# A state of 64 columns in place of block-diagonal tiles, quadrant products, and a causal mask in the factors' rows and diagonal blocks

## What was changed

The state tile holds 64 columns for each 128 partitions (two heads, one above the other) and no zeros. On odd tiles the two heads are swapped in the state, in B and C and in dt, so that four products of 64 rows by 64 columns fall on four different quadrants of TensorE's array for each pair of tiles. The output lies in two banks, even tiles in ps[4] and odd tiles in ps[5], where the new state's products lie too; so the state products wait for `y_ready`, and VectorE's state update waits for `y_filled` in every turn. VectorE's update is one instruction on 128 partitions, where it was two on 64. The causal mask is split: the block of rows 64 to 127 against columns 0 to 63 gets its value from four further rows of the factors Lsrc and Rsrc, and only the two diagonal blocks of 64 by 64 are added by products with the identity, behind the difference products. On the host the rows of Wb, Wc, Wdt, b_dt and log_a are reordered.

```diff
+        def y_tile(k, rows=slice(0, P)):
+
+            o = (k % 2) * 2 * P + (k // 2) * P
+            return ps[4 + k % 2][rows, o:o + P]
...
-        Sbd = sb("Sbd", [P, KC, P])
-        Sdc = sb("Sdc", [P, KC, P])
+        Sst = sb("Sst", [P, KC, STATE])
+        Sdc = sb("Sdc", [P, KC, STATE])
...
+            for half in range(2):
+
+                block = slice(64 * half + 2 * ROWS, 64 * half + 2 * ROWS + NG)
+                link(g.memset(Lsrc[64:128, :, block], 1.0))
+                link(g.memset(Rsrc[0:64, :, block], MASKED))
...
-                    g.tensor_tensor(Sdc[:, :, :], Sbd[:, :, :], dec[:, :, c:c + 1].broadcast_to([P, KC, P]),
+                    g.tensor_tensor(Sdc[:, :, :], Sst[:, :, :], dec[:, :, c:c + 1].broadcast_to([P, KC, STATE]),
                                     ALU.mult).then_inc(Sdc_ready, 1)
...
                 def state(c):
                     dve.wait_ge(s_filled, at(s_filled, b, c + 1))
                     if c:
-                        if c or later(b):
-                            dve.wait_ge(Sdc_ready, at(Sdc_ready, b, c))
-
-                        dve.wait_ge(y_filled, at(y_filled, b, c + 1))
-                    for hh in range(2):
-                        q = slice(64 * hh, 64 * hh + 64)
-                        src = ps[5][q, :].rearrange("p (k n) -> p k n", k=KC)[:, :, q]
-                        if c:
-                            ins = v.tensor_tensor(Sbd[q, :, q], src, Sdc[q, :, q], ALU.add)
-                        else:
-                            ins = v.tensor_copy(Sbd[q, :, q], src)
+                        dve.wait_ge(Sdc_ready, at(Sdc_ready, b, c))
+                    dve.wait_ge(y_filled, at(y_filled, b, c + 1))
+                    src = ps[5][:, 0:HALF // 2].rearrange("p (k n) -> p k n", k=KC)
+                    if c:
+                        ins = v.tensor_tensor(Sst[:, :, :], src, Sdc[:, :, :], ALU.add)
+                    else:
+                        ins = v.tensor_copy(Sst[:, :, :], src)
                     ins.then_inc(S_ready, 1)
...
-                        ins = v.scalar_tensor_tensor(s, s, cols_s[:, k, 5:6], ps[4][:, k * P:(k + 1) * P],
-                                                     ALU.mult, ALU.add)
+                        ins = v.scalar_tensor_tensor(s, s, cols_s[:, k, 5:6], y_tile(k), ALU.mult, ALU.add)
...
-                v.memset(Sbd[0:64, 0, 64:128], 0.0)
-                chS(dve, b, v.memset(Sbd[64:128, 0, 0:64], 0.0))
...
                     for k in range(KC):
-                        t_.matmul(ps[4][:, k * P:(k + 1) * P], Sbd[:, k, :], ECv[:, k, c * P:(c + 1) * P],
-                                  start=k == 0, stop=True, skip_group_check=k > 0)
+                        for r in range(2):
+                            q = slice(64 * r, 64 * r + 64)
+                            hh = (r + k) % 2
+                            t_.matmul(y_tile(k, slice(64 * hh, 64 * hh + 64)), Sst[q, k, :],
+                                      ECv[q, k, c * P:(c + 1) * P], start=k < 2, stop=True,
+                                      skip_group_check=k >= 2)
 
                 pe.wait_ge(Xd_ready, at(Xd_ready, b, c + 1))
                 pe.wait_ge(Mt_ready, at(Mt_ready, b, 2 * c + 2))
                 for h in range(HEADS):
                     k, hh = h // 2, h % 2
-                    ins = t_.matmul(ps[4][64 * hh:64 * hh + 64, k * P:(k + 1) * P],
+                    r = (hh + k) % 2
+                    ins = t_.matmul(y_tile(k, slice(64 * hh, 64 * hh + 64)),
                                     XB[:, c % 2, 0, h * STATE:(h + 1) * STATE],
-                                    Mt[:, c % 2, hh * HALF + k * P:hh * HALF + (k + 1) * P],
+                                    Mt[:, c % 2, r * HALF + k * P:r * HALF + (k + 1) * P],
                                     start=c == 0, stop=True, skip_group_check=c > 0)
                 ins.then_inc(y_filled, 1)
...
-                        t_.matmul(ps[s][:, :], identb[:, :], causal[:, :, :].rearrange("p a n -> p (a n)"),
+                        r = slice(64 * s, 64 * s + 64)
+                        t_.matmul(ps[s][:, :], Lw[r, c * P:(c + 1) * P], R8[r, :, c * P:(c + 1) * P],
                                   start=True, stop=False)
                     for s in range(2):
                         r = slice(64 * s, 64 * s + 64)
-                        t_.matmul(ps[s][:, :], Lw[r, c * P:(c + 1) * P], R8[r, :, c * P:(c + 1) * P],
-                                  start=False, stop=True).then_inc(cd_filled, 1)
+                        for d in (slice(0, 64), slice(64, 128)):
+                            ins = t_.matmul(ps[s][d, :].rearrange("p (a n) -> p a n", a=NG)[:, :, d],
+                                            identb[r, r], causal[r, :, r], start=False, stop=True)
+                        ins.then_inc(cd_filled, 1)
...
                     if c or later(b):
                         pe.wait_ge(S_ready, at(S_ready, b, c))
-                    for h in range(HEADS):
-                        r, o = slice(64 * (h % 2), 64 * (h % 2) + 64), slice(h * 64, h * 64 + 64)
-                        ins = t_.matmul(ps[5][r, o], XB[:, c % 2, 1, o], XB[:, c % 2, 0, o], start=True, stop=True)
+                        pe.wait_ge(y_ready, at(y_ready, b, c))
+                    for k in range(KC):
+                        for r in range(2):
+                            hh = (r + k) % 2
+                            o, x = k * P + 64 * r, k * P + 64 * hh
+                            ins = t_.matmul(ps[5][64 * r:64 * r + 64, k * STATE:(k + 1) * STATE],
+                                            XB[:, c % 2, 1, o:o + STATE], XB[:, c % 2, 0, x:x + STATE],
+                                            start=True, stop=True)
                     ins.then_inc(s_filled, 1)
...
+    heads = [2 * k + (r + k) % 2 for k in range(KC) for r in range(2)]
+    states = np.concatenate([np.arange(h * STATE, (h + 1) * STATE) for h in heads])
```

More of the change, by code:

```diff
@@ L44 @@
 SD_MOD, SD_MIX, SD_ALL = 11, 13, 17
-SP_ALL = 46
+SP_ALL = 48
 DT_FLOOR = 2.0 ** -60
-CHAINS = {"A": 4, "V": 9, "D": 7, "S": 4, "G": 20, "R": 45}
+CHAINS = {"A": 4, "V": 9, "D": 7, "S": 3, "G": 20, "R": 45}
 PER_BATCH = {}
@@ L266, in adaln_block @@
         vz = ftmp[:, 3:5, :].rearrange("p a n -> p (a n)").rearrange("p (h n) -> p h n", h=FH)
-        msel = Sbd[:, 0, :]
+        msel = Sst[:, 0:2, :].rearrange("p a n -> p (a n)")
         junk = oT_
@@ L547, in _ @@
             link(g.memset(phase[:, 1, 1, :], PI / 2))
-            link(g.memset(Sbd[:, :, :], 0.0))
-            link(g.memset(Sdc[:, :, :], 0.0))
             link(g.memset(boff[:, :], 0.0))
@@ L2025 @@
         "x": arr("L0_attn_input_tensor"),
-        "wxT": arr("L0_attn_Wx").T, "wzT": arr("L0_attn_Wz").T, "wbT": arr("L0_attn_Wb").T,
-        "wcT": arr("L0_attn_Wc").T, "wdtT": np.pad(arr("L0_attn_Wdt").T, ((0, 0), (0, 32 - HEADS))),
+        "wxT": arr("L0_attn_Wx").T, "wzT": arr("L0_attn_Wz").T, "wbT": arr("L0_attn_Wb")[states].T,
+        "wcT": arr("L0_attn_Wc")[states].T,
+        "wdtT": np.pad(arr("L0_attn_Wdt")[heads].T, ((0, 0), (0, 32 - HEADS))),
         "woT": arr("L0_attn_Wout").T, "cols": by_partition(columns),
-        "bdt": np.tile(np.pad(arr("L0_attn_b_dt"), (0, 32 - HEADS)), 4)[:, None], "loga": arr("L0_attn_log_a"),
+        "bdt": np.tile(np.pad(arr("L0_attn_b_dt")[heads], (0, 32 - HEADS)), 4)[:, None],
+        "loga": arr("L0_attn_log_a")[heads],
         "mask": arr("L0_ffn_attention_mask").reshape(MB * L, L),
```

## What the kernel has to compute

```python
def step(state, inp):                      # per token, 8 heads, STATE = HEAD_DIM = 64
    x_t, b_t, c_t, dt_t = inp
    decay = jnp.exp(dt_t * a)[..., None, None]
    b_bar = dt_t[..., None] * b_t
    state = decay * state + b_bar[..., None] * x_t[:, :, None, :]
    y_t = jnp.einsum('bhn,bhnp->bhp', c_t, state)
    return (state, y_t)
...
y = _ssd_scan(xh, b, c, dt, a)
y = y + d_param[None, None, :, None] * xh
mean = y.mean(axis=(1, 3), keepdims=True)   # over all tokens of a head
var = y.var(axis=(1, 3), keepdims=True)
```

## Where the time went without the edit

| | |
|---|---|
| time, median of 3 runs | 1465.38 us (1464.57 to 1468.33) |
| the profiled execution: its time, its span | 1465.41 us, 1463.4 us |
| granted clock over the span | 0.988 of full speed |
| TensorE busy | 1403.8 us (96%), 8,803 products |
| VectorE busy | 996.6 us (68%) |
| ScalarE busy | 689.1 us (47%) |
| GpSimd busy | 308.5 us (21%) |
| chain that ended last, by engine | TensorE 85%, VectorE 8%, issue 4%, ScalarE 1%, GpSimd 1% |

### One profiled run, no edit

The page is one execution under the profiler, slowest core; times in us unless marked ns, Lnnn a source line. Parts: engine busy times, 40 slices in busy tenths (PEclk is TensorE's granted clock), DMA queues, the critical chain, the costliest instruction groups (busy, mean ns, idle before and its releaser), DMA issues.

```text
span 1463.4 us, 23472 instructions
## 1 busy us (share of the span) xinstructions
PE 1403.8 (96%) x8803; PEld 862.6 (59%) x8803; DVE 996.6 (68%) x2849; ACT 689.1 (47%) x1351; POOL 308.5 (21%) x386
## 2 busy tenths in 40 slices
PE   8999999999999999999999999999999997999984
PEld 4447645676457665576456764576655763567543
DVE  2426797477874787477974778747874779747682
ACT  4443543645455562635436454555626354462312
POOL 3004201341104301142013411043011420133110
PEclk9999999999999999999999999999999998999998
DMA  8000001020000100020010200001000200101010
GB/s 299 10 0 30 15 15 48 3 75 29 26 23 17 61 30 26 22 78 15 15 48 2 76 30 26 22 18 61 29 26 22 77 15 15 47 4 46 29 48 4
DMA packets 47552, 54.24 MB, mean 37 GB/s; under 512 B 7625, under 2 KB 42313, under 8 KB 47441
## 3 DMA queue, kind: packets, MB, share of 16 engines
q1 hardware_dynamic: 41424, 46.41, 9.5%
q0 software_dynamic: 6016, 6.35, 1.7%
HBM read 34.84 MB, written 17.85 MB: 36 GB/s over the span
## 4 chain that ended last, share of the span: by engine, by line
PE 85%; DVE 8%; issue 4%; ACT 1%; POOL 1%; DMA 0%; POOLq 0%; SPq 0%; DVEq 0%
PE ps L1563 41%; PE ps L1729 8%; PE ps L1678 5%; PE ps L1637 4%; PE ps L1630 4%; DVE yst L1166 3%; PE ps L1690 2%; PE ps L1649 2%; PE ps L1869 2%; PE ps L1879 2%; PE ps L1664 2%; PE ps L1655 2%; PE ps L1668 1%; PE ps L1834 1%; PE ps L1800 1%
## 5 line engine op out<-in xcount | busy, mean ns | idle before, releaser
L1563 PE MATMUL ps<-xT,wb_s 128*128 128x512 f32 x512 | 232.9, 601 | 3.6 <-ACT xT L722 3.5
L1563 PE MATMUL ps<-xT,wc_s 128*128 128x512 f32 x512 | 225.4, 593 | 0.0
L1563 PEld LDWEIGHTS ps<-xT,wc_s 128*128 128x128 f32 x512 | 96.1, 190 | 112.3 <-issue 111.9
L1563 PEld LDWEIGHTS ps<-xT,wb_s 128*128 128x128 f32 x512 | 94.1, 191 | 113.1 <-issue 104.5
L1047 DVE SCALAR_TENSOR_TENSOR xT<-xc,cols_s,xT 128x512 f32<-128x512 f32 x192 | 134.8, 748 | 2.7
L1563 PE MATMUL ps<-hT,wx_s 128*128 128x512 f32 x256 | 117.7, 603 | 1.6 <-ACT hT L680 1.2
L1563 PE MATMUL ps<-hT,wz_s 128*128 128x512 f32 x256 | 112.8, 593 | 0.1
L1729 PE MATMUL ps<-CT,xT 128*128 128x256 f32 x512 | 111.9, 379 | 0.9 <-DVE xT L1226 0.9
L747 ACT ACTIVATE BT<-ps 128x512 f32<-128x512 f32 x64 | 37.9, 592 | 150.4 <-PE ps L1563 150.4
L1729 PEld LDWEIGHTS ps<-CT,xT 128*128 128x128 f32 x512 | 97.2, 190 | 17.8 <-issue 5.0
L788 ACT ACTIVATE XB<-ps 128x512 f32<-128x512 f32 x64 | 38.3, 599 | 138.0 <-PE ps L1649 138.0
(11 more groups left out here) (299 smaller groups left out, 2637.5 us busy)
## 6 DMA issues: line engine op xcount, KB each, us to landing
xr<-x SPq DMA_DIRECT2D x8, 1024.0 KB, 9.2
x_scratch<-xr SPq DMA_DIRECT2D x32, 256.0 KB, 2.1
out<-EC SPq DMA_DIRECT2D x32, 256.0 KB, 2.1
BT<-x SPq DMA_DIRECT2D x7, 1024.0 KB, 5.6
modrow<-mod_scratch SPq DMA_DIRECT2D x8, 512.0 KB, 6.6
w_s<-w SPq DMA_DIRECT2D x2, 1024.0 KB, 11.5
BT<-x SPq DMA_DIRECT2D x2, 512.0 KB, 5.2
xT<-wmod SPq DMA_DIRECT2D x1, 1024.0 KB, 9.4
```

The lines of the kernel that those rows point to most:

```text
L1563: ins = t_.matmul(bank[:, :], w[:, k, m * P:(m + 1) * P], rhs[:, k, half * HALF:(half + 1) * HALF], start=k == 0, stop=k == nk - 1)
```

## Expected

TensorE was taken to set the scan loop's time, 5.59 us a turn. Savings of 5.4 us a batch, 43 us in eight, take 1465 to 1422; allowing for late VectorE, 1425 us, range 1408 to 1446.

## On the chip

The kernel now needs 2.7% less time.

The changed kernel takes 1426.68 us (median of 4 runs, 1425.95 to 1427.52) against 1465.54 us for the kernel before (median of 4). The ratio is 0.9734, with a 95% interval of 0.9718 to 0.9749: 38.9 us less. The forecast was 1425 us.

What follows compares the result with a forecast made beforehand.

Steps and rivals of the forecast that it cites:

- four quadrants at work at once: Carried output in the scan's loop: 16 overlapping 64 by 64 instructions take about 0.6 us a turn, not 1.14, saving 0.55.
- The mask: Causal mask in the scan's loop: two full-width instructions of 0.30 us, with bubbles; quadrant products save some 0.3 us.
- The sum: Saving per batch: 2.7 us in turns 1 to 3, 0.3 in turn 0, 2.4 in turns 4 to 6; 5.4 us.
- VectorE runs late: Turns 3 to 5 also carry the next batch's statistics, 0.7 to 2.1 us, so they save a little less.
- the halved update: VectorE's state update in the scan's loop falls from 0.86 to 0.43 us; no saving in kernel time was stated.
- The end of the loop: Statistics behind the loop, 2.39 us for the first four, stay; the loop's saving moves them forward whole.
- The other side: Quadrants don't overlap: 16 carried instructions take 0.14 us each, 1.1 us more a turn, near 1500 us; chance of slower 0.04.

## Review

### Why the prediction was right

The forecast was 1425 us, in 1408 to 1446, and the kernel took 1426.68 us, for 1465.54 before. Its mechanism held, and the mask in it was sized too large. Below, a turn is one pass of the scan's loop (one chunk), and a piece's time in the chain is the distance to the next piece of the chain of work that ended last.

*The main cause: four quadrants at work at once.* The carried output is the part that comes from the state of the chunks before. The forecast took the pace of products on row quarters of 32, 0.037 us an instruction, as a sign that four quadrants of 64 by 64 would overlap as well, and put the 16 instructions of the carried output at 0.6 us a turn in place of 1.14. They take 0.60 us in the chain, in place of 1.09. This carries the larger part of the gain: with only the swap of heads undone, so that the same 16 instructions fall on two quadrants, they took 1.02 us a turn and the kernel 1448.23 us, 21.6 us more. The Trainium skill, TensorEngine Tiling (Array Packing), section Tiling Modes, lists the 64 by 64 mode as four tiles, and tiles as independent; the trace agrees, with 0.60 us on four and 1.02 us on two.

*The mask: right in kind, too large in size.* This is the step that missed. The forecast took the two full-width mask instructions at 0.30 us each, "with bubbles", and a saving of some 0.3 us a turn. It is 0.20: mask and differences together went from 0.43 + 0.32 to 0.32 + 0.23 us. There were no bubbles: the group of the mask shows 0.0 us idle. TensorE's timeline of the kernel before, with the transposes ahead of the mask and the differences behind it:

```profile
643.57 0.60 PE L1655 MATMUL ps<-ident,BT 128*128 128x128 f32 x4
644.01 0.59 PE L1664 MATMUL ps<-causal,identb 128*128 128x512 bf16 x2
644.54 0.39 PE L1668 MATMUL ps<-xc,Lw 64*128 64x512 bf16 x2
```

The mask starts before the transposes end (644.01, for 644.17) and ends after the differences start (644.60, for 644.54), so its 0.59 us of busy time, 0.30 us an instruction, hold overlap with its neighbours, and its share of the chain is 0.43 us. The carried products were oversized in the same way, but less: 1.14 us by the count and 1.09 in the chain, so that 0.49 us were saved and not 0.55. With the mask change alone the kernel took 1451.03 us, 14.8 us less; the chain gives 0.20 us in each of 7 turns and 0.40 us ahead of the loop, 1.8 us a batch, 14.4 in eight.

*The sum.* The forecast had 0.85 us a turn and 5.4 us a batch, 43 us, less 3 us for a late VectorE. Its 2.7 us for turns 1 to 3 and 2.4 us for turns 4 to 6 are not three times 0.85 (2.55), but together they are six times 0.85, so the later turns' smaller saving was never in the total. Measured: 0.69 us in turns 1 to 6, 0.20 in turn 0 and 0.40 ahead of the loop, 4.74 us a batch. The forecast had 1.06 us too much in the turns, and nothing for the 0.40 us that the mask saves ahead of the loop. In eight batches that is 5.3 us too much; the 3 us taken off for VectorE, which were not needed, and 1 us that the median shows beyond the loops (38.9 us, for 37.9) offset most of it. So the mechanism is not luck, but coming within 2 us is in part.

*VectorE runs late: named rightly, but it costs nothing.* The forecast expected the turns that carry the next batch's statistics to save less. They saved the same 0.69 us: from one turn's within-chunk output to the next it was 5.60, 5.59 and 5.16 us, and is 4.91, 4.91 and 4.47. VectorE's skip term ended at 637.84 us and TensorE's state products, which now wait for it, started at 638.52: 0.7 us later, 0.14 us of it hand-over. This room comes from the shorter update. With the state update in two instructions again, 0.86 us for 0.42, the skip term came 1.1 us later, TensorE waited 0.51 us for it once a batch, and the kernel took 1435.06 us, 8.4 us more. The forecast named the halved update without giving it a price; the trace explains 5 us of the 8.4, and the rest is open.

*The end of the loop.* The forecast said that the statistics behind the loop stay and move forward whole. They did: from the masking of the last scores at 648.05 on the chain is VectorE's, as before, and the first four statistics still take 2.39 us. The last carried products of a batch run beside this work and off the chain, so their 0.49 us isn't in the 4.73.

*The other side.* The forecast put the time near 1500 us if quadrants didn't overlap at all. Nothing of that is to be seen; even on two quadrants 16 instructions took 1.02 us, less than the 8 full-size ones (1.09 us).

### What to carry to other kernels

Where a block-diagonal operand is padded with zeros, look at which part of TensorE's array each product uses, and arrange neighbouring products so that they fall on different quadrants: cutting the products alone was worth 0.07 us a turn here, the arrangement 0.42. Take the price of a group from the distances of the chain, not from busy time over count, when groups overlap. And when the engine that sets the turn is made faster, check the next one in its fullest turn rather than in the usual one: VectorE was idle for 1.65 us or more ahead of its update in turns 1 to 3, but in the fullest turn it finished only 0.7 us before TensorE started on its result, and two delays of 0.55 us, without idle time between them, used that up.

### What the runs showed of the hardware

- Four products of 64 rows by 64 columns overlap also where two of them write the same bank at different partitions: the even tile's two products go to ps[4], the odd tile's two to ps[5], and 16 instructions took 0.60 us (0.0375 us each), against 1.02 us on two quadrants (0.064 us each). If each quadrant is busy for twice 0.064 us an instruction there, some 3.4 are at work at once on four quadrants (an estimate from these two numbers), so two on one bank are among them. The Trainium skill, TensorEngine Tiling (Array Packing), section Restrictions and Gotchas, says that different row tiles can't access the same bank at the same time; the two products of a bank lie on different rows of the array, and this pace doesn't fit that. No run gives each of the four its own bank, so whether the shared bank costs a little isn't shown.
- Between products of 128*64, 64*64 and again 128*64 no idle time shows: they start at 628.78, 629.40 and 629.99 us, each as the one before ends in the chain. Whether a change of shape costs anything inside these times isn't shown.
- VectorE's addition of 128 by 256 took 0.42 us, the same as one of 64 by 256 (0.421 us), so an update in two halves of the partitions costs twice (0.86 us), and what stands behind it starts 0.55 us later.
